# Second inverse: one 64-row by 128-column product per round in place of two 128-row by 64-column ones

## The edit

In the second inverse a round is one product: the stationary operand is [R Z], 64 rows by 128 columns, the moving one R, 64 rows by 64 columns, and both results, R R and Z R, land in the upper and lower half of `inv_ps`. Z and R are symmetric and commute, so Z R is R Z. TensorE now waits for both operands ahead of the product, and VectorE no longer waits for a second one. The last round computes R R too, which nothing uses. The first inverse keeps its two products.

```diff
                 elif what.startswith("round"):
                     k = int(what[5:])
+                    if b == 1:
+
+                        wait(pe, z_ready, ROUNDS - 1 + k)
+                        nc.tensor.matmul(inv_ps[:, 0:K], rounds[0:K, k % 2], rounds[0:K, k % 2, 0:K],
+                                         start=True, stop=True).then_inc(inv_product, 1)
+                        return
                     r_now = rounds[:, k % 2, 0:K]
                     if k < ROUNDS - 1:
                         nc.tensor.matmul(inv_ps[0:K, 0:K], r_now, r_now, start=True, stop=True).then_inc(inv_product, 1)
-                    wait(pe, z_ready, b * (ROUNDS - 1) + k)
+                    wait(pe, z_ready, k)
                     mm = nc.tensor.matmul(inv_ps[K:P, 0:K], r_now, rounds[:, k % 2, K:2 * K], start=True, stop=True)
...
-                    if k < ROUNDS - 1:
-                        dve.wait_ge(z_product, b * (ROUNDS - 1) + k + 1)
+                    if b == 0 and k < ROUNDS - 1:
+                        dve.wait_ge(z_product, k + 1)
                     nc.vector.tensor_tensor(rounds[0:K, 1 - k % 2, K:2 * K], inv_ps[K:P, 0:K],
                                             rounds[0:K, k % 2, K:2 * K], ALU.add
                                             ).then_inc(z_ready if k < ROUNDS - 1 else inv_operand, 1)
```

## The program it belongs to

```python
def reference(x, w0, b0, g0, be0, m0, v0, ...):          # x: 16 x 256 x 128 x 128, float32; K = 64
    residual = _bn_lrelu(_conv1x1(x, w0, b0), g0, be0, m0, v0)
    out = _bn_lrelu(_conv1x1(residual, w1, b1), g1, be1, m1, v1)
    out = _bn_lrelu(_conv1x1(out, w2, b2), g2, be2, m2, v2)
    Vt = (out + residual).reshape(b_, K, hw)
    Vt = Vt / (L1_EPS + jnp.sum(jnp.abs(Vt), axis=2, keepdims=True))
    mat = jnp.einsum('bkn,bjn->bkj', Vt, Vt)             # 64 x 64 for each image, symmetric
    mat_inv = jnp.linalg.inv(mat)
    proj = jnp.einsum('bkj,bjn->bkn', mat_inv, Vt)
    pf = jnp.einsum('bkn,bcn->bkc', proj, x.reshape(b_, c_, hw))
    return jnp.einsum('bkn,bkc->bcn', Vt, pf).reshape(b_, c_, h_, w_)
```

## Baseline

| what | value |
|---|---|
| median of 3 runs | 295.1 us (293.74 to 321.15) |
| profiled execution, own time | 295.86 us |
| its span, slowest core (core 4) | 294.1 us; the eight cores 289.7 to 294.1 |
| granted TensorE clock, mean of the cores | 0.930 to 0.944 |
| busy: PE, DVE, ACT, POOL | 249.8, 158.3, 124.7, 103.4 us |
| chain that ended last: PE | 84% of the span |

### Profiler output for the unedited kernel

One profiled execution on the slowest core, in us unless ns is written; L12 is line 12 of the kernel. 1 busy time (PEld: TensorE's weight loads), 2 busy tenths in 40 slices (PEclk: granted clock), 3 DMA queues, 4 the chain that ended last, 5 costly groups with the idle time before them and its releaser, 6 DMA issues.

```text
span 294.1 us, 7472 instructions; the slowest of 8 cores (289.7 to 294.1 us)
## 1 busy us (share of the span) xinstructions
PE 249.8 (85%) x3244; PEld 127.0 (43%) x3244; DVE 158.3 (54%) x235; ACT 124.7 (42%) x130; POOL 103.4 (35%) x266
## 2 busy tenths in 40 slices
PE   0368769999999999999999999999999699999000
PEld 0234454555465555566655653433333344443000
DVE  0017467468558755888888876912333326565100
ACT  2035425444443544344344357424777164545000
POOL 1104484576558556736646637610000000000000
PEclk9999979999999999999999999999999778888655
DMA  6999968556844865554753003334899859999996
GB/s 142 308 306 318 268 194 227 166 173 245 272 134 172 287 203 159 217 181 125 273 168 123 2 2 144 145 159 178 342 360 343 328 228 351 348 349 345 358 348 247
DMA packets 22484, 67.92 MB, mean 231 GB/s; under 512 B 1716, under 2 KB 1844, under 8 KB 18356
## 3 DMA queue, kind: packets, MB, share of 16 engines
q1 hardware_dynamic: 22016, 67.12, 67.2%
q10 hardware_dynamic: 436, 0.34, 0.6%
HBM read 33.89 MB, written 33.55 MB: 229 GB/s over the span
## 4 chain that ended last, share of the span: by engine, by line
PE 84%; DMA 4%; ACT 2%; DVE 1%; issue 1%; ACTq 0%
PE gram_ps L323 24%; PE conv_ps L284 21%; PE conv_ps L373 15%; PE out_ps L373 7%; PE out_ps L296 6%; PE out_ps L305 5%; DMA w0T<-w_t 4%; PE inv_ps L342 2%; ACT r L451 1%; PE inv_ps L353 1%; PE inv_ps L335 0%; PE inv_ps L344 0%; PE inv_ps L351 0%; DVE xs L559 0%; ACT o L458 0%
## 5 line engine op out<-in xcount | busy, mean ns | idle before, releaser
L255 POOL COPY s_quads<-s_all 32x256 f32<-32x256 f32 x256 | 100.8, 394 | 76.0 <-DVE s_all L545 61.8
L284 PE MATMUL conv_ps<-xs,w0T 32*64 32x256 f32 x2048 | 63.8, 396 | 14.2 <-DMA w0T<-w_t 11.9
L538 DVE STREAM_TRANSPOSE turned<-xs 128x1024 f32<-128x1024 f32 x64 | 74.9, 1214 | 0.6 <-PE gram_ps L323 0.6
L323 PE MATMUL gram_ps<-turned 128*64 128x320 f32 x512 | 74.6, 436 | 0.0
L284 PEld LDWEIGHTS conv_ps<-xs,w0T 32*64 32x64 f32 x2048 | 48.8, 138 | 30.8 <-issue 22.2
L323 PEld LDWEIGHTS gram_ps<-turned 128*64 128x64 f32 x512 | 36.3, 137 | 36.7 <-issue 11.0
L373 PE MATMUL conv_ps<-s_all,proj 64*128 64x512 f32 x176 | 49.7, 669 | 0.0
L479 ACT ACTIVATE xs<-conv_ps 128x1024 f32<-128x1024 f32 x33 | 33.5, 1022 | 25.7 <-PE conv_ps L373 25.7
L451 ACT ACTIVATE r<-conv_ps,bn_bias,bn_scale 128x1024 f32<-128x1024 f32 x16 | 19.3, 1203 | 55.0 <-PE conv_ps L284 55.0
L545 DVE TENSOR_TENSOR s_all<-r,s_all 128x1024 f32<-128x1024 f32 x16 | 19.5, 1221 | 37.8 <-ACT s_all L464 37.8
L458 ACT ACTIVATE o<-out_ps,bn_bias,bn_scale 128x1024 f32<-128x1024 f32 x16 | 19.2, 1203 | 21.9 <-PE out_ps L296 21.9
(11 more groups left out here) (61 smaller groups left out, 92.9 us busy)
## 6 DMA issues: line engine op xcount, KB each, us to landing
xs<-x_steps SPq DMA_DIRECT2D x64, 512.0 KB, 7.5
out_steps<-xs SPq DMA_DIRECT2D x32, 1024.0 KB, 9.1
w0T<-w_t ACTq DMA_DIRECT2D x1, 256.0 KB
w<-w_t ACTq DMA_DIRECT2D x2, 32.0 KB, 10.0
vecs<-vec_cols ACTq DMA_DIRECT2D x1, 7.5 KB, 11.0
```

The source lines that it names most:

```text
L255: nc.gpsimd.tensor_copy(s_quads[i * SIDE:(i + 1) * SIDE, t % 2, c, k], s_all[held, t, i * HALF:(i + 1) * HALF]).then_inc(s_placed, 1)
L284: mm = nc.tensor.matmul(conv_ps[c * K:(c + 1) * K, i, t % 2 * HALF:(t % 2 + 1) * HALF], w0T[own, k, ct], xs[own, t % X_SLOTS, ct, k, c * H ...
L323: mm = nc.tensor.matmul(gram_ps[c * K:(c + 1) * K, 0:GW], turned[:, t % 2, m, C:GW], turned[:, t % 2, m, :], start=(first and q == 0), sto ...
L538: nc.vector.transpose(turned[:, t % 2, own, 0:C].rearrange("p m (j b) -> p m j b", b=SIDE), xs[:, t % X_SLOTS].rearrange("p ct k (m a) -> ...
```

## Timing with the edit

Run time went down by 1.1%.

| what | before | after |
|---|---|---|
| median of all four runs | 294.55 us | 291.2 us |
| ratio, 95% interval | | 0.9891 (0.987 to 0.9911) |
| profiled execution, own time | 295.86 us | 290.62 us |
| its span, slowest core | 294.1 us (core 4) | 288.8 us (core 1) |
| second inverse, first product to start of the projection, median of 8 cores | 30.3 us | 27.1 us |

The account below looks back on a forecast made before the run. TensorE sets the rounds' pace, with ScalarE's 1.02 us plus wait as floor; DMA engines bound the end. Rounds save 2.7 us, serial rounds cost 0.2, so 2.5 us comes off nearly whole: 292.6 us, range 290.4 to 295.3 us.

Parts of the forecast that it names:

- That the change between the rounds' tile shape and the outputs' empties the array, and costs time.: Second inverse, round to output: about 0.26 us pass, including emptying the array between 128 by 64 and 64 by 128 tiles.
- The size of the gain per round: 0.12 to 0.27 us, likeliest 0.18.: Second inverse, 15 rounds with an output: period falls from 1.32 us to between 1.05 and 1.2 us, together 2.7 us.
- ScalarE was named as the floor: Rounds with an output: ScalarE's 1.02 us on an output group plus its wait for TensorE limits the period.
- The new product needs only the upper rows, so it should run beside the second row half.: Second inverse on TensorE: the new product, in the outputs' tile shape, overlaps the second row half of the neighbouring outputs.
- Z ahead of the product is hidden where an output follows.: Rounds with an output: the added dependence is hidden; VectorE ends at 214.67, well before the output's end at 215.22.
- The serial rounds lose 0.1 to 0.3 us.: Rounds 15 to 17, no output behind them: waiting for Z costs part of one 0.23 us addition twice.
- The hole of the DMA engines passes the gain on to the end.: After the inverse: earlier second-image outputs fill the 4.5 us DMA hole, so 2.5 us comes off the end nearly whole.
- the DMA engines ran full from 206 us: From 206 us to the end, the DMA engines run full except in a hole after the inverse.
- The way to a loss, 296.0 us: Second inverse: product still waits for array to empty, wider weight load lengthens the step, serial rounds add 0.3 us.

## Afterwards

### Why the prediction was right, and which of its terms were off

The kernel became 1.1% faster (ratio 0.9891, 0.987 to 0.9911; 294.55 to 291.2 us), where 295.1 to 292.6 us had been forecast, within 2% and faster. The main cause: the rounds of the second inverse now have the tile shape of the output products between which they stand, 64 rows by 128 columns, so TensorE no longer empties its array between the two. That was 0.20 us of the 0.24 us by which a round with its output fell, from 1.32 to 1.08 us (its period, below).

- **That the change between the rounds' tile shape and the outputs' empties the array, and costs time.** Right. With the same single product taken over 128 rows, the period rose to 1.42 us and the kernel was slower than before (1.007, 1.0041 to 1.0099). With the two old products cut to the upper 64 rows, 64 by 64 tiles, the period stayed at 1.32 us. In both, an output group behind a round took 1.06 us, and a group behind another output takes 0.86 us: a change of shape costs 0.20 us. The rest, 0.04 us, is 0.26 us for the two old products, which ran side by side, against 0.22 us for the new one. The shape pays only because one product does the work of both: with the product issued twice in that shape the period was 1.30 us. In the Trainium skill, TensorEngine Tiling (Array Packing), Key Properties, it says "Changing tiling mode (not just tile) drains the TensorE"; the 0.20 us of these traces agree.
- **The size of the gain per round: 0.12 to 0.27 us, likeliest 0.18.** It was 0.24 us, 15 x 0.24 = 3.6 us and not 2.7 us. ScalarE was named as the floor, 1.02 us for a group and its wait. The floor is TensorE's upper row half: issuing the product twice in the upper rows took the period from 1.08 to 1.30 us, and issuing the second one in the lower rows left it at 1.08 us. So a 64-column product costs 0.22 us in its own row half, and 0.86 + 0.22 = 1.08 us. That this lies just above ScalarE's 1.02 us, so that the forecast range held, is luck. In the Trainium skill, TensorE: Matmul & The Clock Gate, Part 3, The mechanism, a weight load overlaps matmuls in flight only where the row group differs. The prices in these two runs fit that, but the records do not: the load of the first round's product ran from 206.28 us, while the output ahead still held the product back, to 206.55 us. So what fills the 0.22 us stays open.
- **"The new product needs only the upper rows, so it should run beside the second row half."** Right in the sense just given: it runs beside the lower half's output product, and takes its full 0.22 us from the upper half.
- **Z ahead of the product is hidden where an output follows.** Right, but barely: in one such round Z is ready at 209.56 us and the product starts at 209.80 us, held by the array; where no output stands between, two products follow each other after 1.06 us, 0.02 us under the period of 1.08 us.
- **The serial rounds lose 0.1 to 0.3 us.** Too small: 0.42 us, from 2.18 to 2.60 us between the last output and the first product of the corrections behind the rounds. Only part of an addition, twice, had been counted. A whole addition more (0.24 and 0.22 us) stands ahead of each of two products, the issue ahead of the first takes 0.14 us and not 0.04 us, and the last round's product takes 0.42 us against 0.31 us; one product in place of two gave back 0.18 us in the round between. With the last two rounds put back to the old products the stretch was 2.09 us.
- **The hole of the DMA engines passes the gain on to the end.** Right, and this is what turned a shorter inverse into a shorter kernel. The hole, the idle time of the DMA engines after the inverse, shrank from 4.5 to 1.5 us (median of the cores), the inverse from 30.3 to 27.1 us, and the time from the projection to the end stayed at 60 us. With one 128 by 128 product the inverse took 32.8 us and the hole 6.9 us. In all three the inverse less the hole is 25.6 to 25.9 us. An inverse of about that length leaves no hole, an estimate from these differences: most of what can be had here is had. That the DMA engines ran full from 206 us was read a little early: between 206 and 210 us their share was 0.83.
- **The way to a loss, 296.0 us: the product still waits for the array, its wider load lengthens the step, and the serial rounds add 0.3 us.** It did not come with 64 rows. With 128 rows it did: 1.42 us a round, and the kernel 1.007 times the one before. Of its 0.9 us over 295.1 us, 0.3 us are the serial rounds; the other 0.6 us were not worked out.

The two errors, +0.9 us on the rounds and about -0.2 us on the serial ones, partly cancel: 3.6 - 0.42 = 3.2 us against 2.5 us forecast.

### What to carry to other kernels

Small products placed between large ones should have the tile shape of the large ones, even if they use half of the array: here that was worth 0.20 us each time, five times the 0.04 us that the product itself became cheaper. It pays if the small product still costs no more than before: issued twice in that shape, it gave back 0.02 us a round and no more. Price such a product by the period with it less the period without it (1.08 - 0.86 us), and not by its share of the chain of waits (0.06 us). And before adding up such gains, look for the idle time of the resource that ends the kernel, here a DMA hole of 4.5 us after the inverse, since it is the most that can be won.

### What the runs showed that was not expected

- What a change of tile shape costs shows with the output group behind it: 1.06 us behind a 128 by 64 product and 0.86 us behind another output, also where a 128 by 64 product comes next.
- Two 128 by 64 products side by side took 0.26 us between outputs, and one 128 by 128 product with the same results 0.37 us. Fewer products are not faster by themselves.
- A whole second product, 64 by 128 over 64 columns, cost 0.22 us on the row half that was full and nothing on the other one (where it also wrote to another PSUM bank).
- Between VectorE's end and the product that it released, 0.04 us passed where the product has one wait (the test products, which wait for `inv_operand`) and 0.14 us where a second one, for `z_ready`, follows it. Why was not tried.
